# Attention over eight cores: cosine products and normalisation read PSUM on VectorE, with another use of the PSUM banks

**Trace summary.** How to read it: one execution, slowest core, us unless ns; L and a number is a source line. 1 busy time by engine, 2 the same in 40 slices (tenths; PEclk the granted TensorE clock), 3 DMA queues, 4 the chain that set the end, 5 groups by cost and what they waited for, 6 DMA issues and landing times. The chain is left out here.

```text
span 617.4 us, 6915 instructions; the slowest of 8 cores (612.2 to 617.4 us)
## 1 busy us (share of the span) xinstructions
PE 531.3 (86%) x2302; PEld 281.3 (46%) x2302; DVE 432.8 (70%) x814; ACT 277.5 (45%) x462; POOL 331.4 (54%) x158
## 2 busy tenths in 40 slices
PE   0846796878899989989989989999987997999985
PEld 0524453344445435445535445554444464444553
DVE  5666669547965965975894895764178667887575
ACT  2554543424444444445535444444443214888421
POOL 9300575745867797797797798887915000000000
PEclk9957899979999999999999999999999799999998
DMA  8174740461451262242243143000000000000000
GB/s 214 54 159 133 176 121 0 96 163 68 102 147 68 69 144 96 68 101 86 69 102 74 63 115 92 0 2 0 1 0 2 1 1 1 1 1 1 2 1 17
DMA packets 15957, 40.27 MB, mean 65 GB/s; under 512 B 3617, under 2 KB 6049, under 8 KB 15922
## 3 DMA queue, kind: packets, MB, share of 16 engines
q1 hardware_dynamic: 15922, 39.83, 25.2%
HBM read 6.20 MB, written 0.26 MB: 10 GB/s over the span
## 5 line engine op out<-in xcount | busy, mean ns | idle before, releaser
L598 POOL TENSOR_TENSOR prob_sum<-prob_sum,probs 128x1024 f32<-128x1024 f32 x92 | 239.7, 2605 | 56.4 <-ACT probs L672 49.4
L672 ACT ACTIVATE probs<-ps_s 128x512 f32<-128x512 f32 x256 | 143.9, 599 | 136.1 <-PE ps_s L852 131.6
L744 DVE TENSOR_REDUCE maxima<-ps_p 128x1 f32<-128x512 f32 x224 | 145.1, 682 | 83.7 <-PE ps_p L891 83.6
L860 PE MATMUL ps_o<-probs,v_tm 128*64 128x512 f32 x512 | 126.7, 616 | 0.0
L851 PE MATMUL ps_s<-q_hi_twice,k_hi_lo 128*128 128x512 f32 x256 | 109.9, 429 | 4.6 <-DMA q_lo_shift<-shift_fm 3.1
L891 PE MATMUL ps_p<-k_hi_lo,q_hi_twice 128*128 128x512 f32 x224 | 92.9, 433 | 24.1 <-DVE maxima L744 18.9
L852 PE MATMUL ps_s<-q_lo_shift,k_hi_one 128*128 128x512 f32 x256 | 102.7, 401 | 0.0
L891 PEld LDWEIGHTS ps_p<-k_hi_lo,q_hi_twice 128*128 128x128 f32 x224 | 42.6, 190 | 74.0 <-DVE maxima L744 35.2
L598 POOL TENSOR_TENSOR prob_sum<-probs 128x1024 f32<-128x1024 f32 x16 | 38.8, 2425 | 61.1 <-ACT probs L672 60.9
L1725 POOL TENSOR_TENSOR rest_fm<-h_fm_e,x_fm 128x256 f32<-128x256 f32 x2 | 1.4, 726 | 128.7 <-DVE h_fm_e L1754 128.7
L851 PEld LDWEIGHTS ps_s<-q_hi_twice,k_hi_lo 128*128 128x128 f32 x256 | 49.3, 192 | 38.4 <-issue 21.1
(11 more groups left out here) (274 smaller groups left out, 634.8 us busy)
## 6 DMA issues: line engine op xcount, KB each, us to landing
swapped<-rot SPq DMA_DIRECT2D x30, 256.0 KB, 2.4
q_hi_twice<-swapped SPq DMA_DIRECT2D x28, 256.0 KB, 4.4
k_hi_lo<-rot SPq DMA_DIRECT2D x16, 256.0 KB, 3.7
q_lo_shift<-rot SPq DMA_DIRECT2D x16, 256.0 KB, 4.6
k_hi_lo<-swapped SPq DMA_DIRECT2D x14, 256.0 KB, 3.7
k_hi_one<-swapped SPq DMA_DIRECT2D x14, 256.0 KB, 5.1
q_hi_twice<-q_hi_twice SPq DMA_DIRECT2D x4, 256.0 KB, 4.1
x_tm<-in_x SPq DMA_DIRECT2D x2, 256.0 KB, 3.8
```

The lines of the kernel that those rows point to most:

```text
L598: pool.tensor_tensor(prob_sum[c][:], first[:], probs[u % 4][:], ALU.add).then_inc(added, 1)
L672: act.activation(probs[u % 4][:, h], ps_s[:, i % BANKS], ACT.Exp, scale=DH ** -0.5).then_inc(exp_done, 1)
L744: dve.tensor_reduce(maxima[:, c, j:j + 1], ps_p[:, bank], AX.X, ALU.max).then_inc(prep_read[bank], 1)
L860: last = pe.matmul(ps_o[own[h], :], t.v_tm[:, k], probs[u % 4][:, h], start=(k == 0), stop=(k == TT - 1))
```

**Starting point.**

- time, median of 3 runs: 626.14 us (625.66 to 628.76)
- the profiled execution: 619.22 us, span of its slowest core 617.4 us
- spans of the 8 cores: 612.2 to 617.4 us
- busy share of the span: PE 86%, VectorE 70%, GpSimd 54%, ScalarE 45%

**Task.**

```python
h = (x - mu) * rsqrt(var + LN_EPS) * ln_scale + ln_bias
c_q, c_kv = h @ w_down_q.T, h @ w_down_kv.T
q = (c_q @ w_up_q.T).reshape(b, s, H, DH).transpose(0, 2, 1, 3)
k = (c_kv @ w_up_k.T).reshape(b, s, H, DH).transpose(0, 2, 1, 3)
v = (c_kv @ w_up_v.T).reshape(b, s, H, DH).transpose(0, 2, 1, 3)
q, k = rope(q), rope(k)            # e*cos - o*sin, e*sin + o*cos
attn = softmax(einsum('bhqd,bhkd->bhqk', q, k) * scale)
out = einsum('bhqk,bhkd->bhqd', attn, v)
out = out.transpose(0, 2, 1, 3).reshape(b, s, H * DH) @ w_out.T + residual
# then: FFN with 8 experts and top 2, a second attention, a quantised FFN, layer norms between
```

**Change tried.** The cosine product of the rotary embedding, for the pairs from 2 on, is made in four halves of 128x512 that read the projection's bank in PSUM, each after ScalarE has copied it, and write to two buffers of the input stage (h_fm, n_tm); the bank is free again after both. GpSimd's multiplication by the reciprocals and ScalarE's copy of ps_o are gone: VectorE multiplies ps_o by recip at the end of `normalise`. The weighted values alternate between ps_o and ps_x, and the sums and outputs of all but the last chunks take turns in the banks of ps_p. The slots of the rope steps and of `normalise` and `add_y` move.

```diff
--- before.py
+++ after.py
@@ -189,7 +189,7 @@
 
     x_tm = t.x_tm = sb("x_tm", [P, TT, D])
     n_tm = t.n_tm = sb("n_tm", [P, TT, D])
-    h_fm = sb("h_fm", [P, S])
+    h_fm = t.h_fm = sb("h_fm", [P, S])
     wd = sb("wd", [P, 2, P])
     lnp = sb("lnp", [P, 2])
     ln = norm_buffers(sb, sem, "a_ln", TT)
@@ -332,23 +332,23 @@
         elif n == 0:
             self.maxima = [0] * 15 + [1, 1, 2, 1, 1] * 5 + [1, 1] + [0] * 6
             self.turn, self.project = 43, {22: [(0, 0)], 23: [(0, 1)], 25: [(1, 0)], 26: [(1, 1)]}
-            self.vector = rope_at(1, (0, 0, 0, 0, 0, 0), (1, 1)) | rope_at(2, (29, 31, 33, 35, 37, 39), (44, 46))
+            self.vector = rope_at(1, (0, 0, 0, 0, 0, 0), (1, 1)) | rope_at(2, (30, 33, 36, 39), (44, 46), (23, 24, 26, 27))
             self.act = {0: [("hi", 1, 0)], 1: [("hi", 1, 1)], 8: [("take", 2, 0)], 9: [("take", 2, 1)], 12: [("hi", 2, 0)], 14: [("hi", 2, 1)]}
         elif n == 1:
             self.maxima = [0] * 6 + [1, 1, 1, 1, 1, 1, 1, 1, 0] * 4 + [0] * 6
             self.turn, self.project = 43, {14: [(0, 0)], 15: [(0, 1)], 17: [(1, 0)], 18: [(1, 1)]}
-            self.vector = rope_at(3, (20, 23, 26, 29, 32, 35), (40, 44))
+            self.vector = rope_at(3, (22, 26, 30, 34), (40, 44), (15, 16, 18, 19))
             self.act = {5: [("take", 3, 0)], 6: [("take", 3, 1)], 10: [("hi", 3, 0)], 13: [("hi", 3, 1)]}
         else:
             self.maxima = [0] * 2 + [1, 1, 1, 1, 0] * 7 + [1, 1, 1, 1] + [0] * 7
             self.turn, self.project = 43, {11: [(0, 0)], 12: [(0, 1)], 14: [(1, 0)], 15: [(1, 1)]}
-            self.vector = rope_at(n + 2, (18, 21, 24, 27, 30, 33), (37, 44))
+            self.vector = rope_at(n + 2, (19, 23, 28, 32), (37, 44), (12, 13, 15, 16))
             self.act = {4: [("take", n + 2, 0)], 5: [("take", n + 2, 1)], 9: [("hi", n + 2, 0)], 12: [("hi", n + 2, 1)]}
         for i in range(2):
 
             if n >= 1 - i:
                 for slot, part in zip(late_slots(n), ("normalise", "add_y")):
-                    self.vector.setdefault(slot[i] + 1, []).append((part, 2 * n - 1 + i))
+                    self.vector.setdefault(slot[i], []).append((part, 2 * n - 1 + i))
         if n >= PAIRS - 2:
             self.project = {}
         if n == PAIRS - 1:
@@ -362,11 +362,14 @@
         return sum(self.maxima[:slot])
 
 
-def rope_at(m, rope, lo):
+def rope_at(m, rope, lo, cos_half=()):
 
     at = {}
+    for i, slot in enumerate(cos_half):
+        at.setdefault(slot, []).append(("cos_half", m, i))
+    names = ("sin", "add") if cos_half else ("sin", "cos", "add")
     for i, slot in enumerate(rope):
-        at.setdefault(slot, []).append((("sin", "cos", "add")[i % 3], m, i // 3))
+        at.setdefault(slot, []).append((names[i % len(names)], m, i // len(names)))
     for o, slot in zip((1, 0), lo):
         at.setdefault(slot, []).append(("lo", m, o))
     return at
@@ -382,8 +385,7 @@
 LAST_SUMS_AT, LAST_OUT_AT = (6, 33), (18, 43)
 FIRST_LANE_AT = 47
 LAST_SUMMED = 3
-SCALE_AT = (4, 12)
-LAST_SCALE_AT = (3, 10)
+ROTATED = 2 * PAIRS - 3
 
 
 BANKS = 3
@@ -405,11 +407,20 @@
     for n in range(-1, PAIRS):
         step = Step(n)
         for slot in range(3 * UNITS):
+            for i in range(2):
+                for at, kind in zip(late_slots(n), ("sums", "out")):
+                    if 1 - i <= n < PAIRS - 1 and slot == at[i]:
+                        order += [(kind, 2 * n - 1 + i)]
             order += [("max", n + 1, *which_maximum(r)) for r in range(step.maxima_before(slot), step.maxima_before(slot + 1))]
             if slot == step.turn and n + 1 < PAIRS:
                 order += [("turn", n + 1)]
             order += [("project", n + 2, *oc) for oc in step.project.get(slot, ())]
-    return {use: (i % BANKS, i // BANKS) for i, use in enumerate(order)}
+    return {use: (i % BANKS, i // BANKS) for i, use in enumerate(order)}, dict(zip(order[BANKS:], order))
+
+
+def cos_halves(m, o, c):
+
+    return 4 * (m - 2) + 2 * o + c + 1
 
 
 def latent_attention(nc, ctx, t, d):
@@ -431,13 +442,13 @@
     k_hi_lo = [[sb(f"k_hi_lo{p}{h}", [P, S], F32R) for h in range(2)] for p in range(AHEAD)]
     q_lo_shift = [[sb(f"q_lo_shift{p}{h}", [P, S], F32R) for h in range(2)] for p in range(2)]
     k_hi_one = [[sb(f"k_hi_one{p}{h}", [P, S], F32R) for h in range(2)] for p in range(2)]
-    uses = bank_uses()
+    uses, use_before = bank_uses()
+    cos_part = [t.h_fm[:], t.n_tm[:].rearrange("p k f -> p (k f)")]
     t.prep_uses = [1 + max(before for bank, before in uses.values() if bank == i) for i in range(BANKS)]
 
     rot = [sb(f"rot{o}", [P, S]) for o in range(2)]
     swapped = [sb(f"swapped{o}", [P, S]) for o in range(2)]
     ones = sb("ones", [P, DH])
-    o_raw = sb("o_raw", [P, QC])
     sums_turned = sb("sums_turned", [P, QC // BLOCK, BLOCK])
     recip_turned = sb("recip_turned", [P, QC // BLOCK])
     recip = sb("recip", [P, QC])
@@ -470,8 +481,29 @@
     swapped_in = [sem(f"b_swapped_in{o}") for o in range(2)]
     shuffled = sem("b_shuffled")
     sin_done, cos_done, rot_done = sem("b_sin"), sem("b_cos"), sem("b_rot")
+    cos_half_done = sem("b_cos_half")
     qk_done, exp_done, pv_done, added = sem("b_qk_done"), sem("b_exp_done"), sem("b_pv_done"), sem("b_added")
-    o_copied, sum_done, recip_done, norm_done = sem("b_o_copied"), sem("b_sum_done"), sem("b_recip_done"), sem("b_norm_done")
+    sum_done, recip_done, norm_done, late_turned = (sem(f"b_{n}") for n in ("sum_done", "recip_done", "norm_done", "late_turned"))
+    o_bank = (ps_o, ps_x)
+
+    def sums_bank(c):
+
+        if c < ROTATED:
+            return ps_p[:, uses["sums", c][0]]
+        return ps_s[:, 0] if c == 2 * PAIRS - 1 else ps_p[:, 0]
+
+    def out_bank(c):
+
+        if c < ROTATED:
+            return ps_p[:, uses["out", c][0]]
+        return ps_s[:, 1] if c == 2 * PAIRS - 1 else ps_p[:, 0]
+
+    def out_full(c):
+
+        if c < ROTATED:
+            bank, before = uses["out", c]
+            return prep_full[bank], before + 1
+        return out_done, c - ROTATED + 1
     out_done, y_added = sem("b_out_done"), t.y_added
     CONSTS = 4 + 4 + 1
 
@@ -574,14 +606,6 @@
                 pool.wait_ge(prep_read[bank], before + 1)
             pool.tensor_tensor(first_cos[o], rot[o][:], t.cos[:], ALU.mult).then_inc(first_cos_done, 1)
 
-        def scale(c):
-
-            pool.wait_ge(recip_done, 3 * (c + 1))
-            pool.wait_ge(o_copied, c + 1)
-            if c > 0:
-                pool.wait_ge(out_done, c)
-            pool.tensor_tensor(o_norm[:], o_raw[:], recip[:], ALU.mult).then_inc(norm_done, 1)
-
         for n in range(PAIRS):
             for c in range(NQC):
 
@@ -596,9 +620,6 @@
                         pool.wait_ge(sum_done, 2 * n + c - 1)
                     first = probs[(u - 1) % 4] if k == 1 else prob_sum[c]
                     pool.tensor_tensor(prob_sum[c][:], first[:], probs[u % 4][:], ALU.add).then_inc(added, 1)
-                    for i in range(2):
-                        if n >= 1 - i and u == (LAST_SCALE_AT if n == PAIRS - 1 else SCALE_AT)[i]:
-                            scale(2 * n - 1 + i)
 
     def scalar(act):
         def wait_placed(m):
@@ -633,12 +654,6 @@
 
             act.wait_ge(rot_done, 2 * m + o + 1)
             act.copy(swapped[o][:].bitcast(F32R) if m else first_hi[o][:], rot[o][:]).then_inc(hi_done, 1)
-
-        def copy_o(c):
-            act.wait_ge(pv_done, TT * (c + 1))
-            if c > 0:
-                act.wait_ge(norm_done, c)
-            act.copy(o_raw[:], ps_o[:]).then_inc(o_copied, 1)
 
         parts = {"take": take, "hi": hi}
         for o in range(2):
@@ -670,11 +685,6 @@
                     i = 2 * (UNITS * n + u) + h
                     act.wait_ge(qk_done, i + 1)
                     act.activation(probs[u % 4][:, h], ps_s[:, i % BANKS], ACT.Exp, scale=DH ** -0.5).then_inc(exp_done, 1)
-                if u == 1 and n > 0:
-                    copy_o(2 * n - 1)
-                if u == 9:
-                    copy_o(2 * n)
-        copy_o(2 * PAIRS - 1)
         t.first_lane.scalar(act)
 
     def vector(dve):
@@ -699,13 +709,25 @@
             wait_swap(m, o)
             dve.tensor_tensor(rot[o][:], rot[o][:], t.cos[:], ALU.mult).then_inc(cos_done, 1)
 
+        def rope_cos_half(m, i):
+            o, c = divmod(i, NQC)
+            bank, before = uses["project", m, o, c]
+            dve.wait_ge(prep_read[bank], before + 1)
+            if m > 2:
+                dve.wait_ge(rot_done, 2 * (m - 1) + o + 1)
+            half = slice(c * QC, (c + 1) * QC)
+            dve.tensor_tensor(cos_part[o][:, half], ps_p[:, bank], t.cos[:, half], ALU.mult).then_inc(cos_half_done, 1)
+
         def rope_add(m, o):
             dve.wait_ge(sin_done, 2 * m + o + 1)
             if m == 0:
                 dve.wait_ge(first_cos_done, o + 1)
                 x_cos = first_cos[o]
+            elif m >= 2:
+                dve.wait_ge(cos_half_done, cos_halves(m, o, NQC - 1))
```

(70 more changed lines are left out.)

**After the run.** The edit cost 5.0% of the run time.

The kernel after takes 651.43 us (649.96 to 652.62) against 625.9 us for the kernel before: a ratio of 1.050, 95% interval 1.042 to 1.058. On another chip the same kernel took 645.4 us against 622.0 us, a ratio of 1.034, interval 1.027 to 1.041. The prediction was 621.5 us, between 614.0 and 628.5.

A forecast was written before the change was run, and what follows sets the result against it. TensorE was taken to set attention's pace, waiting mostly for VectorE to empty ps_p banks. About 5 to 6 us of matmul waits saved, 1 us lost to bank uses: 626.1 - 4.6 = 621.5 us, between 614 and 628.5.

The forecast's parts named there:

- the one from VectorE's work to TensorE's waits: Attention stage: shorter VectorE pieces let a third of the 14.0 + 4.4 us of matmul waits go, about 5 to 6 us.
- VectorE's sum: VectorE in the attention stage: total work grows by some 3 us, in pieces of 0.7 us instead of 1.9 us.
- 5 to 6 us of the matmuls' waits: TensorE in attention: a third of 14.0 + 4.4 us of matmul waits was expected to go.
- a piece of 0.68 us on VectorE hardly makes TensorE wait: Attention, three banks in rotation: a 1.9 us VectorE piece makes TensorE wait, one of 0.7 us hardly.
- the strongest way to be wrong: Projection banks held until the cosine half: TensorE waits about 1 us more at six to seven places per pair, 632 us; slower 0.20.
- the other rope products may become 1 to 2 us shorter in all: Rope on VectorE: less SBUF work of GpSimd beside it may shorten the other products, priced at 1 to 2 us.
- 0.68 us for a half: VectorE's cosine halves: each priced at 0.68 us from the addition to y_fm, same shape with a PSUM operand.
- 0.69 us for the product with the reciprocals: VectorE's normalisation: each added product priced at about 0.69 us by the single one VectorE already makes.
- VectorE's 10.4 us more: VectorE in attention: 15 added products with the reciprocals, at about 0.69 us each, 10.4 us more.
- the forecast had 1 us: Banks in attention: four more bank uses per pair were expected to lose 1 us again.
- The 7 us less for the cosines: VectorE's rope: twelve cosine products of 1.94 us replaced by 24 halves of 0.68 us, 7.0 us less.

**Why the prediction was wrong.**

The forecast was 4.6 us faster; the kernel was slower by 5.0%, and by 3.4% (1.027 to 1.041) in a second comparison on a chip where no core of the executions compared had a long stretch at a clock of 0.81.

**The main cause.** The rope's work on VectorE got new places: the cosine halves stand right behind the normalisation, in the slots of the projections, and the sine products one slot later than before. With that part undone and all else kept, the kernel took 624.7 us against 619.6 us (ratio 1.008); with it alone it took 637.2 us (1.029). With its clock at 1.0, a steady pair of heads (one round of the attention's loop) takes 51.8 us instead of 49.4 us on TensorE, with the same 45.9 us of busy time in it. The loss comes in the two ways below, and a lower clock behind some of the pauses comes on top.

**The step that failed** is the one from VectorE's work to TensorE's waits. The forecast had VectorE's sum grow by some 3 us over the whole stage, in shorter pieces, and 5 to 6 us of the matmuls' waits go. VectorE's busy time grew by 2.6 us in each steady pair (38.0 to 40.6 us), and the matmuls' waits for it grew from 16.3 to 28.0 us (core 2, 160 to 430 us).

**First way: the halves in front of the maxima.** The forecast said that a piece of 0.68 us on VectorE hardly makes TensorE wait, where one of 1.9 us does. The price was right (0.68 us measured), the conclusion wrong: what counts is what already stands in the queue at that place. The timeline of core 2, kernel after (start, us, engine, line), at the projections of one pair:

```profile
294.90 0.72 DVE L749 STREAM_TRANSPOSE sums_turned<-ps_p 128x512 f32<-128x512 f32 x1 [1.89 <-PE ps_p L915]
...
295.65 0.25 DVE L751 RECIPROCAL recip_turned<-sums_turned 128x16 f32<-128x16 f32 x1
...
295.94 0.71 DVE L755 STREAM_TRANSPOSE recip<-recip_turned 128x512 f32<-128x512 f32 x1
...
296.69 0.69 DVE L760 TENSOR_TENSOR o_norm<-ps_x,recip 128x512 f32<-128x512 f32 x1
...
297.29 0.68 DVE L783 TENSOR_REDUCE maxima<-ps_p 128x1 f32<-128x512 f32 x1
297.89 0.68 DVE L719 TENSOR_TENSOR h_fm<-ps_p,cos 128x512 f32<-128x512 f32 x1
298.72 0.69 PE L936 MATMUL ps_p<-k_hi_lo,q_hi_twice 128*128 128x512 f32 x2 [1.61 <-DVE h_fm L719]
...
300.66 0.47 PE L872 MATMUL ps_p<-c_parts,w_hi 128*128 128x512 f32 x1 [1.25 <-DVE h_fm L719]
```

L749, L751, L755 and L760 are the normalisation, L783 a maximum, L719 a cosine half. VectorE works almost without a gap from 294.90 to 298.57, and only then has it done with the half that frees the next bank. TensorE stands still for 1.61 us and then, for the second half, 1.25 us. In the kernel before the whole passage has one such wait, of 0.68 us, and it is the maxima that end it:

```profile
287.32 0.50 PE L891 MATMUL ps_p<-k_hi_lo,q_hi_twice 128*128 128x512 f32 x1 [0.68 <-DVE maxima L744]
```

Four added reductions of the same size at these places, which nobody waited for, took the pair from 49.4 to 50.6 us (the whole kernel by 1.3%); when TensorE also had to wait for them before it used a projection's bank again, it was 51.2 us (2.7% in all). So VectorE's time at the place costs 1.2 us and the hold on the banks 0.6 us, where the pieces come on top of the whole cosine products; in the changed kernel those are gone, and a part of this is given back. The forecast had named the hold as the strongest way to be wrong, at 632 us, with a chance of one in five for slower. The hold is there, but at two places in each pair, not six or seven, and it is the smaller part of the loss; nor does the 632 us follow from its terms, as 1 us at six or seven places in each of seven pairs is over 40 us.

**Second way: the sine products meet GpSimd.** The forecast said that the other rope products may become 1 to 2 us shorter in all, as GpSimd has less to do. The low parts and the additions did, by 5.3 us between 110 and 480 us on core 2, but the ten sine products took 30.3 us instead of 14.3 us. Core 2, kernel after:

```profile
255.32 5.70 POOL L622 TENSOR_TENSOR prob_sum<-prob_sum,probs 128x1024 f32<-128x1024 f32 x2 [1.55 <-ACT probs L687]
...
255.48 3.30 DVE L705 TENSOR_TENSOR swapped<-swapped,sin 128x1024 f32<-128x1024 f32 x1
258.70 0.68 DVE L783 TENSOR_REDUCE maxima<-ps_p 128x1 f32<-128x512 f32 x1
```

Core 2, kernel before:

```profile
292.75 1.22 DVE L695 TENSOR_TENSOR swapped<-swapped,sin 128x1024 f32<-128x1024 f32 x1
...
293.28 2.92 POOL L598 TENSOR_TENSOR prob_sum<-prob_sum,probs 128x1024 f32<-128x1024 f32 x1 [0.56 <-ACT probs L672]
```

Started 0.16 us behind GpSimd's addition (about 2.4 us when nothing disturbs it), the sine product takes 3.30 us; started 0.53 us ahead of one, it takes 1.22 us, and the addition is the one that grows. It is the same instruction on the same operands; what differs is who started first. The Trainium skill's page "SBUF — State Buffer", section "SBUF: two separate sides", says that a VectorE instruction with two SBUF inputs and a GpSimd instruction that reads SBUF exclude each other for a whole instruction, whoever starts first; by that rule the product would take the rest of the addition and then its own 1.2 us, an estimate of 3.4 us (2.4 - 0.16 + 1.2), and the measured 3.30 us agrees with it. With the sine products and additions of the rope put back in their old slots, and the halves left where they were, the median sine product was 1.22 us again, the same pair took 50.3 instead of 52.4 us, and the kernel 632.6 us (1.022). The waits show how the two ways meet. On core 2 between 160 and 430 us the halves brought 11.4 us of waits of matmuls, and 11.3 us with the sine products in their old slots. The waits of matmuls for the maxima in the same stretch (total, times, longest) were, in the kernel before:

```profile
PE ps_p L891 <- DVE maxima L744: 12.0, 15, 1.3
```

with the halves, and the sine products and additions in their old slots:

```profile
PE ps_p L936 <- DVE maxima L783: 5.6, 7, 1.2
```

and in the kernel after:

```profile
PE ps_p L936 <- DVE maxima L783: 13.3, 19, 1.2
```

With the two whole cosine products of 1.9 us gone from each pair, 6.4 us of these waits go; the slowed sine products take just that away again. The shares of the two ways therefore don't add up to 2.4 us.

**What came on top: the clock.** The forecast left TensorE's clock out. Core 2, kernel after, two passages of the halves and the stretch behind each (from:to in us, length, then the busy time and count of PE, PEld, DVE, ACT and POOL, then the granted clock):

```profile
244.80:248.30 3.50, 1.74 (x7) 1.19 (x8) 2.27 (x4) 0.28 (x2) 2.35 (x1) 1.00 0.37 150
248.30:251.70 3.40, 3.40 (x10) 1.80 (x10) 1.98 (x3) 1.95 (x4) 0.29 (x1) 0.50 0.05 20
...
297.00:301.00 4.00, 1.15 (x5) 0.63 (x5) 3.35 (x6) 1.26 (x3) 2.36 (x1) 1.00 0.33 131
301.00:305.00 4.00, 4.00 (x18) 1.99 (x17) 1.99 (x4) 2.16 (x4) 0.80 (x1) 1.00 0.18 72
```

In the first, TensorE was busy for 1.74 us of 3.50 us, in which the end of the first pause and all of the second lie, and was then granted 0.5 (1.2 GHz) for 3.4 us, which makes that pair 53.4 instead of 51.8 us, 1.6 us more. In the second, one pair later, the same pauses of 1.61 and 1.25 us were followed by no fall; on each of the four cores without a long stretch at 0.81, one pair in four had one. In the kernel before and in the kernel with the cosine part undone no core had such a stretch in any steady pair. With the cosine part alone seven of eight cores had one in all four steady pairs shown, and with the sine products back all cores had three, so that kernel gains less than its 2 us per pair promise. That the pauses bring the falls about is read from this coming together; no run isolates it.

**What of the sum held.** 0.68 us for a half and 0.69 us for the product with the reciprocals were right. The new banks and that product on VectorE gain 0.4 us in a steady pair (49.0 us against 49.4 us), so together with the banks VectorE's 10.4 us more did no harm there, as the forecast had it. In all, though, this part costs 0.8% of the kernel (624.7 us against 619.6 us), where the forecast had 1 us; 1.9 us of it is seen in the last distance of two casts, and where the rest lies was not traced. The 7 us less for the cosines were priced right too, and the longer sine products took more than twice that back.

**What stays open.** In the profiled execution of the first comparison four cores ran for about 160 us at a clock of 0.81 and spanned 641.9 to 648.6 us instead of 628.5 to 635.8 us; in each of its three other executions two or four cores had a mean clock of 0.90 to 0.91 and the longest spans. So the 5.0% hold this clock as well, and the 3.4% of the second comparison are the better measure of the change. Whether the change makes the lower clock more likely isn't settled: on each of three other chips the kernel before, too, had four cores at a mean clock of 0.83 to 0.92 in one of its seven or eight executions, and the kernel after had it in one of four on the second chip. How the 0.8% of the banks divide between the sums and outputs in the rotation and the product on VectorE was not tried.

**What to carry to other kernels.**

When an in-order engine empties the banks for another, price a new piece of work by what stands before it in its queue and by how many banks are left at that moment, not by its own length: four pieces of 0.68 us right behind a normalisation cost more than two of 1.9 us spread over the quiet part of the loop. A work item with two SBUF operands on VectorE beside long GpSimd additions is worth 1.2 or 3.3 us by who starts first, so look in the timeline at the starts of both before and after a slot is moved. And where the fed engine is TensorE, add to every new pause what the granted clock may do after it.

**What the runs showed of the hardware.**

- A VectorE product of 128x1024 from two SBUF operands took 1.22 us when it started 0.53 us ahead of a GpSimd addition and 3.30 us when it started 0.16 us behind one; products of 128x512 with one operand in PSUM and the reductions from PSUM stayed at 0.67 to 0.69 us throughout.
- Two pauses of TensorE of 1.6 and 1.3 us close together, in a core that is busy nine tenths of the time otherwise, were in some pairs followed by 3.4 us, at times 6.8 us, at a granted clock of 0.5, and in others by none; each stretch of 3.4 us cost its pair about 1.5 us.
- A granted clock of 0.81, between the two levels, held on four cores for about 160 us, from about 138 to 298 us of the span, while the other four had none of it. The Trainium skill's page "TensorE: Matmul & The Clock Gate", section "Seeing it yourself", tells of a peak-current limit of 13/16 for a whole die when three or more of its cores run dense matmuls. The level agrees (13/16 is 0.81). The extent does not: cores 0, 1, 4 and 5 had it, two of each group of four, and it ended near 298 us while all cores went on as before. The windows of core 4, kernel after:

```profile
210.00:280.00 70.00, 66.52 (x225) 34.62 (x223) 53.77 (x68) 28.01 (x47) 43.30 (x18) 0.80 0.32 83
280.00:290.00 10.00, 9.41 (x33) 4.06 (x33) 9.12 (x13) 3.93 (x6) 8.19 (x4) 0.81 0.21 52
...
300.00:310.00 10.00, 9.36 (x40) 4.89 (x36) 5.95 (x11) 3.94 (x8) 6.88 (x3) 1.00 0.09 22
```
